# Layer-norm statistics of two graphs per instruction, softmax maxima of two heads subtracted on GpSimd, stores queued seven sets behind

## The edit

The four graphs' statistics of a norm come from two `bn_stats` instructions, each over two graphs whose elements are interleaved, so that what the instruction gives for its even and odd elements is one graph's count, mean and sum of squares each; `bn_aggr` and its step `moments` are gone, and GpSimd's `deviation` takes the sum of squares times 1/128 plus epsilon in one instruction. For units 0 and 1 (`ON_POOL`) GpSimd subtracts the maxima from the scores in SBUF ahead of the transpose, and TensorE's four matmuls for them are left out. The queue of loads and stores alternates, with a set's store seven sets behind the load. All four lists of part 2 are in a new order (those of ScalarE and VectorE are cut here).

```diff
--- before.py
+++ after.py
@@ -40,6 +40,7 @@
 EPS = 1e-5
 SLOPE = 0.2
 BIG = 5.0 * 2.0 ** 98
+ON_POOL = (0, 1)
 XS = (0, 1)
 ZS = (0, 1, 2, 3)
 NZ = len(ZS)
@@ -69,34 +70,36 @@
 
 
 POOL_ORDER = [
-    (3, "bias", 0), (4, "deviation", 1), (5, "deviation", 2), (4, "scale_x", 1), (4, "scale_x", 2),
-    (6, "deviation", 3), (2, "deviation", 0), (4, "scale_x", 3), (3, "residual", 0),
+    (3, "deviation", 1), (2, "subtract", 1), (4, "deviation", 2), (3, "scale_x", 1), (3, "scale_x", 2),
+    (5, "deviation", 3), (1, "deviation", 0), (3, "scale_x", 3), (1, "bias", 0), (2, "residual", 0),
+    (1, "subtract", 0),
 ]
 ACT_ORDER = [
...
 ]
 DVE_ORDER = [
...
 ]
 PE_ORDER = [
-    (3, "edge_scores", 3), (1, "transpose", 0), (4, "transpose_s", 1), (2, "mix_heads", 1), (1, "values", 0),
-    (2, "mix_heads", 2), (1, "transpose_s", 0), (2, "mix_heads", 3), (4, "scores", 5), (3, "transpose_p", 4),
-    (1, "scores", 0), (3, "mix", 1), (4, "transpose_p", 5), (1, "scores", 1), (1, "transpose_p", 0),
-    (1, "scores", 2), (4, "mix", 2), (1, "transpose_p", 1), (2, "transpose", 1), (1, "scores", 3),
-    (1, "transpose_p", 2), (2, "edge_scores", 0), (2, "edge_scores", 1), (1, "transpose_p", 3),
-    (3, "transpose", 2), (2, "edge_scores", 2), (1, "mix_heads", 0), (3, "values", 1),
+    (4, "edge_scores", 0), (5, "transpose", 2), (4, "edge_scores", 1), (5, "values", 1), (4, "edge_scores", 2),
+    (3, "transpose_p", 3), (4, "edge_scores", 3), (2, "transpose", 0), (3, "mix_heads", 0), (2, "values", 0),
+    (5, "transpose_s", 1), (3, "mix_heads", 1), (2, "transpose_s", 0), (3, "mix_heads", 2), (3, "mix_heads", 3),
+    (2, "scores", 0), (5, "scores", 5), (2, "scores", 1), (4, "transpose_p", 4), (2, "scores", 2),
+    (2, "transpose_p", 0), (4, "mix", 1), (5, "transpose_p", 5), (2, "scores", 3), (2, "transpose_p", 1),
+    (3, "transpose", 1), (5, "mix", 2), (2, "transpose_p", 2),
 ]
 OLDEST = 6
+LAG = 7
 
 
 def program(nc, x, adj, ggnn_w, w_ih, w_hh, b_ih, b_hh, gat_w, gat_b, gat_a, edge_a, one_w, one_a, out):
@@ -164,7 +167,6 @@
         own = sb("own", [R, W])
         c_rows = sb("c_rows", [R, 2])
         b_row = sb("b_row", [P, P])
-        eps = sb("eps", [P, G])
         minus_half = sb("minus_half", [P, G])
         tick = sb("tick", [P, 5 * NZ])
 
@@ -175,8 +177,7 @@
         typ_in = sb("typ_in", [P, NZ, W], I32)
         mask = sb("mask", [P, NZ, 2, W], BF16)
         of_type = sb("of_type", [P, NZ, K - 1, W], I16)
-        stats = sb("stats", [P, NZ, 4, G, 6])
-        mv = sb("mv", [P, NZ, 4, G, 2])
+        stats = sb("stats", [P, NZ, 4, G, 3])
         ve = sb("ve", [P, NZ, 4, G])
         rstd = sb("rstd", [P, NZ, 4, G])
         nmr = sb("nmr", [P, NZ, 4, G])
@@ -291,7 +292,6 @@
         typ_loaded = sems_z("typ_loaded")
         masks_ready = sem("masks_ready")
         first_stats = sem("first_stats")
-        first_moments = sem("first_moments")
         first_added = sem("first_added")
         first_rstd = sem("first_rstd")
         first_shift = sem("first_shift")
@@ -311,6 +311,7 @@
         edge_ready = sem("edge_ready")
         t_ready = sems_z("t_ready")
         top_ready = sems_z("top_ready")
+        sub_ready = sem("sub_ready")
         p_ready = sems_z("p_ready")
         st_ready = sems_z("st_ready")
         o_ready = sems_z("o_ready")
@@ -329,6 +330,9 @@
 
         def y2_graph(it, Z, g):
             return y_all[:, bass.ds(it * (NZ * W) + Z * W + g * P, P)]
+
+        def y2_set(it, Z):
+            return y_all[:, bass.ds(it * (NZ * W) + Z * W, W)]
 
         def graphs(dram, it, n):
 
@@ -412,16 +416,13 @@
 
             for X in XS:
                 sp.wait_ge(edges_ready[X], PAIRS)
-            for Z in ZS:
-                load_types(0, Z)
-            for it in range(1, SETS):
-                for Z in ZS:
-                    sp.wait_ge(masks_ready, sets(it - 1, Z))
-                    load_types(it, Z)
-                for Z in ZS:
-                    store_group(it - 1, Z)
-            for Z in ZS:
-                store_group(SETS - 1, Z)
+            for k in range(SETS * NZ + LAG):
+                if k < SETS * NZ:
+                    if k >= NZ:
+                        sp.wait_ge(masks_ready, k - NZ + 1)
+                    load_types(k // NZ, k % NZ)
+                if k >= LAG:
+                    store_group((k - LAG) // NZ, (k - LAG) % NZ)
             for Z in ZS:
                 sp.wait_ge(out_stored[Z], 16 * (SETS + 1))
 
@@ -432,7 +433,6 @@
             pool.wait_ge(const_pool, 1)
             nc.gpsimd.affine_select(out=ident[:, :], in_=ident[:, :], compare_op=ALU.is_equal, fill=0.0,
                                     base=0, pattern=[[-1, P]], channel_multiplier=1).then_inc(const_pool, 1)
-            nc.gpsimd.memset(eps[:, :], EPS)
             nc.gpsimd.memset(minus_half[:, :], -0.5).then_inc(const_pool, 1)
 
 
@@ -454,10 +454,10 @@
             def step(name, n, Z, it):
                 if name == "deviation":
                     if n == 0:
-                        pool.wait_ge(first_moments, sets(it, Z))
-                    else:
-                        pool.wait_ge(ln_dve[Z], at(it, 9, 3 * n - 1))
-                    nc.gpsimd.tensor_tensor(ve[:, Z, n, :], mv[:, Z, n, :, 1], eps[:, :],
+                        pool.wait_ge(first_stats, sets(it, Z))
+                    else:
+                        pool.wait_ge(ln_dve[Z], at(it, 6, 2 * n - 1))
+                    nc.gpsimd.tensor_scalar(ve[:, Z, n, :], stats[:, Z, n, :, 2], 1.0 / D, EPS, ALU.mult,
                                             ALU.add).then_inc(first_added if n == 0 else ln_pool[Z], 1)
                     if n == 0:
                         pool.wait_ge(first_added, sets(it, Z))
@@ -474,6 +474,11 @@
                     nc.gpsimd.tensor_tensor(g4(x3[:, Z, :]), g4(x1[:, Z, :]),
                                             b_row[:, :].unsqueeze(1).to_broadcast([P, G, P]),
                                             ALU.add).then_inc(y_ready[Z], 1)
+                elif name == "subtract":
+                    s = g4(score[:, Z, n % H, :])
+                    pool.wait_ge(top_ready[Z], at(it, U, n + 1))
+                    nc.gpsimd.tensor_tensor(s, s, top[:, Z, n, :].bitcast(F32).unsqueeze(2).to_broadcast([P, G, P]),
+                                            ALU.subtract).then_inc(sub_ready, 1)
                 elif name == "residual":
                     pool.wait_ge(y_ready[Z], at(it, 4, 1))
                     pool.wait_ge(divided[Z], at(it, 4, 2))
@@ -546,7 +551,7 @@
                 b0, b1 = zbank(Z)[:, 0, :], zbank(Z)[:, 1, :]
                 if name == "normalise":
                     if n:
-                        act.wait_ge(ln_dve[Z], at(it, 9, 3 * n))
+                        act.wait_ge(ln_dve[Z], at(it, 6, 2 * n))
                     else:
                         act.wait_ge(first_shift, sets(it, Z))
 
@@ -717,26 +722,17 @@
                 if name == "statistics":
                     if n:
                         dve.wait_ge(y_ready[Z], at(it, 4, n + 1))
-                    for g in range(G):
-                        src = (y2_graph(it, Z, g), x3[:, Z, cols(g)], y[:, Z, cols(g)], y[:, Z, cols(g)])[n]
-                        last = V.bn_stats(stats[:, Z, n, g, :], src)
+                    src = (y2_set(it, Z), x3[:, Z, :], y[:, Z, :], y[:, Z, :])[n]
+                    for pair in range(0, G, 2):
+                        both = g4(src)[:, pair:pair + 2, :].rearrange("p e d -> p d e")
+                        last = V.bn_stats(stats[:, Z, n, pair:pair + 2, :], both)
                     last.then_inc(ln_dve[Z] if n else first_stats, 1)
-                elif name == "moments":
-
-                    if n:
-                        dve.wait_ge(ln_dve[Z], at(it, 9, 3 * n - 2))
-                    else:
-                        dve.wait_ge(first_stats, sets(it, Z))
-                    V.memset(tick[:, (n + 1) * NZ + Z:(n + 1) * NZ + Z + 1], 0.0)
-                    for g in range(G):
-                        last = V.bn_aggr(mv[:, Z, n, g, :], stats[:, Z, n, g, :])
-                    last.then_inc(ln_dve[Z] if n else first_moments, 1)
                 elif name == "shift":
                     if n:
                         dve.wait_ge(ln_pool[Z], at(it, 6, 2 * n))
                     else:
                         dve.wait_ge(first_rstd, sets(it, Z))
-                    V.scalar_tensor_tensor(out=nmr[:, Z, n, :], in0=mv[:, Z, n, :, 0], scalar=-1.0, in1=rstd[:, Z, n, :],
+                    V.scalar_tensor_tensor(out=nmr[:, Z, n, :], in0=stats[:, Z, n, :, 1], scalar=-1.0, in1=rstd[:, Z, n, :],
                                            op0=ALU.mult, op1=ALU.mult).then_inc(ln_dve[Z] if n else first_shift, 1)
                 elif name == "masks":
 
@@ -924,19 +920,22 @@
                     mm(b0, sel_dst[:, h, :], s_own[:, Z, :], start=False, stop=False)
                     mm(b0, s_rows[:, Z, :], sel_src[:, h, :], start=False, stop=True).then_inc(u_ready[Z], 1)
```

(37 more changed lines are left out.)

## The program it belongs to

```python
def _layernorm(x, axis=-1, eps=1e-05):
    m = jnp.mean(x, axis=axis, keepdims=True)
    v = jnp.var(x, axis=axis, keepdims=True)
    return (x - m) / jnp.sqrt(v + eps)

# L0: three GRU steps, h = GRU(A^T (h W_l), h)          (A = adj != 0)
# L1: f = x W^T + b, four heads of 32 columns:
logits = leaky_relu(s_src[:, :, None, :] + s_dst[:, None, :, :], 0.2)
logits = jnp.where(adj_matrix[..., None] == 1, logits, -9e15)
probs = softmax(logits, axis=2)
out = jnp.einsum('bijh,bjhc->bihc', probs, f)
# L2: leaky((x * a_k) x^T) taken where adj == k + 1, softmax, times x
# L3: h = x W^T; leaky(f_i + f_j) where adj > 0, softmax, times h
x = _layernorm(x + L0(x, adj)); x = _layernorm(x + L1(x, adj))
x = _layernorm(x + L2(x, adj)); x = _layernorm(x + L3(x, adj))
```

## Baseline

| | us |
|---|---|
| median of 3 runs | 743.96 |
| lowest, highest | 740.7, 744.63 |
| span of the profiled execution (its own time 743.92) | 742.2 |
| TensorE busy in the span | 672.6 (91%) |
| VectorE busy | 558.1 (75%) |
| ScalarE busy | 497.8 (67%) |
| GpSimd busy | 233.0 (31%) |
| chain that ended last: PE / DVE / ACT / POOL | 62% / 15% / 14% / 5% |

### One profiled run, no edit

How to read it: one execution, slowest core, us unless ns; L and a number is a source line. 1 busy time by engine, 2 the same in 40 slices (tenths; PEclk the granted TensorE clock), 3 DMA queues, 4 the chain that set the end, 5 groups by cost and what they waited for, 6 DMA issues and landing times.

```text
span 742.2 us, 12091 instructions
## 1 busy us (share of the span) xinstructions
PE 672.6 (91%) x4282; PEld 568.8 (77%) x4313; DVE 558.1 (75%) x1591; ACT 497.8 (67%) x1035; POOL 233.0 (31%) x264
## 2 busy tenths in 40 slices
PE   5999999999999999728889999999999999999763
PEld 3777777777777777517789889988899888989752
DVE  5488888888888887752468888888788788887652
ACT  3576767777777676514466778777787877787542
POOL 0122222222222222210443435534445444455410
PEclk9999999999999999956699999999999999999985
DMA  5303030303030301000000000020000200000000
GB/s 124 86 0 86 1 86 0 86 2 86 1 85 1 86 16 41 1 14 15 0 16 15 3 14 16 15 73 15 2 16 15 72 15 1 15 15 16 15 15 28
DMA packets 45580, 22.48 MB, mean 30 GB/s; under 512 B 3152, under 2 KB 45520, under 8 KB 45520
## 3 DMA queue, kind: packets, MB, share of 16 engines
q1 hardware_dynamic: 44304, 21.70, 10.6%
q10 hardware_dynamic: 1216, 0.00, 0.1%
HBM read 17.51 MB, written 4.19 MB: 29 GB/s over the span
## 4 chain that ended last, share of the span: by engine, by line
PE 62%; DVE 15%; ACT 14%; POOL 5%; issue 2%; DMA 0%; SPq 0%; POOLq 0%; ACTq 0%; DVEq 0%
ACT x L557 6%; PE bank_a L835 6%; PE bank_b L835 6%; PE bank_a L837 5%; PE bank_a L836 4%; PE bank_b L837 4%; PE bank_b L836 4%; POOL rstd L466 4%; DVE nmr L739 2%; DVE top L777 2%; PE bank_b L841 2%; ACT score L588 2%; DVE y L792 2%; PE bank_a L841 2%; ACT prob_t L595 2%
## 5 line engine op out<-in xcount | busy, mean ns | idle before, releaser
L447 POOL TENSOR_TENSOR zh<-z_g,h_t 128x512 f32<-128x512 f32 x32 | 41.2, 1289 | 149.8 <-ACT z_g L532 149.8
L777 DVE TENSOR_REDUCE top<-score 128x4 fp32r<-128x512 f32 x96 | 64.8, 675 | 25.5 <-ACT score L588 24.8
L480 POOL TENSOR_TENSOR x<-x_t,x 128x512 f32<-128x512 f32 x16 | 25.0, 1563 | 146.2 <-DVE x_t L786 146.2
L466 POOL TENSOR_TENSOR rstd<-ve,minus_half 128x4 f32<-128x4 f32 x64 | 64.6, 1010 | 5.0
L520 ACT CAST h_hi<-h_t 128x512 fp32r<-128x512 f32 x32 | 19.8, 619 | 50.1 <-DVE h_t L692 50.1
L470 POOL TENSOR_TENSOR prob_t<-x_t,edge_a_c 128x512 f32<-128x512 f32 x48 | 49.3, 1040 | 10.0 <-ACT x_t L562 10.0
L447 POOL TENSOR_TENSOR zh<-z_g,x_t 128x512 f32<-128x512 f32 x16 | 20.6, 1288 | 98.5 <-ACT z_g L532 98.5
L460 POOL TENSOR_TENSOR ve<-mv,eps 128x4 f32<-128x4 f32 x64 | 12.8, 200 | 92.2 <-DVE mv L732 92.2
L588 ACT ACTIVATE score<-bank_a 128x512 f32<-128x512 f32 x40 | 23.7, 592 | 26.0 <-PE bank_a L925 25.9
L695 DVE TENSOR_TENSOR h_lo<-h_t,h_hi 128x512 fp32r<-128x512 f32 x32 | 22.2, 692 | 21.9 <-ACT h_hi L520 21.9
L588 ACT ACTIVATE score<-bank_b 128x512 f32<-128x512 f32 x40 | 23.7, 592 | 20.7 <-PE bank_b L925 20.7
(11 more groups left out here) (234 smaller groups left out, 2275.7 us busy)
## 6 DMA issues: line engine op xcount, KB each, us to landing
x_in<-in_x SPq DMA_DIRECT2D x8, 512.0 KB, 4.2
typ_in<-in_adj SPq DMA_DIRECT2D x8, 512.0 KB, 5.6
y_all<-in_x SPq DMA_DIRECT2D x8, 512.0 KB, 6.6
typ_in<-in_adj SPq DMA_DIRECT2D x16, 256.0 KB, 3.7
out_x<-score SPq DMA_DIRECT2D x16, 256.0 KB, 2.3
w_raw<-in_L_gnn_w_ih SPq DMA_DIRECT2D x1, 192.0 KB, 3.1
w_raw<-in_L_gnn_weight SPq DMA_DIRECT2D x1, 192.0 KB, 3.3
w_raw<-in_L_gnn_w_hh SPq DMA_DIRECT2D x1, 192.0 KB, 3.3
```

Of the source, the lines that this page charges most:

```text
L447: nc.gpsimd.tensor_tensor(zh[:, X, :], z_g[:, X, :], old[:, X, :], ALU.mult).then_inc(zh_ready[X], 1)
L466: nc.gpsimd.tensor_tensor(rstd[:, Z, n, :], ve[:, Z, n, :], minus_half[:, :], ALU.pow).then_inc(first_rstd if n == 0 else ln_pool[Z], 1)
L777: V.tensor_reduce(top[:, Z, n, :], g4(score[:, Z, n % H, :]), AX.X, ALU.max).then_inc(top_ready[Z], 1)
```

## Forecast, written ahead of the run

The prediction took TensorE to bound part 2: 744 us, less 16 us for its matmuls and 1 us for the norms in the drain, gave 727 us, with a range of 717 to 738 us.

## On the chip

Change in run time: +2.2%.

The kernel after the change takes 758.51 us (median of 4 runs, 757.99 to 761.46) beside 742.33 us of the kernel before on the same chip: ratio 1.0224, 95% interval 1.018 to 1.0269. It is 16 us slower where 17 us faster were forecast. The profiled execution has a span of 756.3 us for 742.2.

What follows compares the result with a forecast made beforehand.

Steps and rivals of the forecast that it cites:

- Part 2 is bound by TensorE; eight matmuls fewer in each of 16 sets give 16 us.: Part 2, steady beats: TensorE busy 48.37 of 50 us; dropping 32 matmul groups of 0.50 us saves 16 us.
- Work moved to GpSimd costs nothing unless TensorE comes to wait for it: Part 2, GpSimd: two added subtractions, some 3.1 us per beat of about 22 us, cost nothing while TensorE need not wait.
- hardly any wait: Part 2, transposes of heads 0 and 1: two or more other TensorE steps after their scores leave time for GpSimd's subtractions.
- The length of a subtraction, put at 1.56 us: GpSimd in part 2: each 128x512 subtraction was given its nearest row's time, 1.56 us, two for each set.
- The statistics pay only in the drain, 1 us.: VectorE's norms: the last set's three each lose an aggregation of 0.46 us in the drain, about 1 us in all.
- idle time of TensorE may come back larger with them: Part 2's new lists: part of TensorE's 3% idle time may go, or come back larger; no size given.
- The way to a slower kernel that was named: Part 2: GpSimd late for a transpose every beat, TensorE idle over 1.2 us more in 16 beats, about 748 us.

## Looking back

### Why the prediction was wrong

**The main cause.** A beat is the time from one set to the next in part 2. In the new lists three of a beat's four shifts (VectorE's instruction for minus mean times rstd, 128x4 elements, two SBUF inputs) start together with a 128x512 instruction of GpSimd and are held to its end: 1.00 us for 0.15. The kernel before has one shift held as long and one for 0.43 us. The shifts lie on the loop of waits that sets the beat, which went from 22.78 to 23.79 us. With nothing but a wait added, which keeps GpSimd from starting its wide instruction until the shift has ended, the shifts took 0.14 to 0.17 us, the beat 21.87 us, and the time fell from 758.51 to 740.86 us, more than all that the change had lost. With the shift written with one SBUF tensor input (four instructions, 0.58 us) it was 748.3 us, and the beat 22.52 us where the clock stayed full.

**"Part 2 is bound by TensorE; eight matmuls fewer in each of 16 sets give 16 us."** This is the step that failed first. With just these matmuls left out of the kernel before (the maxima computed and waited for, but not subtracted), the time fell by 2.6 us (742.73 to 740.14) and the steady beat not at all (22.8 us). 97% busy was read as "bound". But a busy share says that the engine is fed, and not that the others wait for it; with eight matmuls fewer TensorE's busy time in a beat fell from 22.0 to 21.4 us, and it sat idle for the difference. In the kernel before, the chain of waits in these very beats gives TensorE 6.4 of 22.8 us, and the rest to ScalarE, VectorE and GpSimd (power, a held shift of 1.00 us, normalisation). The chain's share over the whole span, 62%, hides this, as part 1 contributes to it. The bound was near all the same: with the statistics alone changed, in the old lists, the beat is 22.1 us and nearly all of its chain is TensorE's (18.7 us). Whether the eight matmuls would pay there was not tried.

**"Work moved to GpSimd costs nothing unless TensorE comes to wait for it", and "hardly any wait".** The first is wrong, as GpSimd's power (the instruction that makes rstd) stands on the same loop; the second holds for the new lists alone, where weight loads waited 6.2 us for subtractions in all of 385 to 700 us. The subtraction alone, in the old lists, cost 13.3 us (743.25 to 756.51), though TensorE's busy time in a beat fell by 0.6 us. The chain of that kernel passes a subtraction of 1.04 us that stands ahead of a norm's power on GpSimd, and a later shift is held for 0.84 us in place of 0.43; the transposes that wait 1.0 us each are beside it. In the new lists leaving the subtraction out made no difference that could be measured in the time (758.51 with, 758.46 without, its four runs from 750.87 to 761.35). The length of a subtraction, put at 1.56 us from the residual's row, was 1.04, as the page before had it for a scaling of the same shape.

**"The statistics pay only in the drain, 1 us."** Alone, in the old lists, they took the kernel from 743.25 to 731.54 us. They shorten VectorE's part of the same loop: its work in a beat falls from 18.7 to 16.6 us, and the beat from 22.8 to 22.1. Of the 12.0 us between the two profiled spans the drain has 1.2, about as forecast, and the twelve beats have 8.2. Of the 2.1 us of VectorE's work 0.6 are a hold that went: the last two shifts of a beat take 0.60 us for 1.21.

**The new lists had no term in the sum**, beyond a remark that idle time of TensorE may come back larger with them. They were read for one question, whether TensorE finds its subtraction done. What stands behind each power on GpSimd, and what stands ahead of the divisions on VectorE, was not asked. Without the subtraction, the new lists and the new order of stores cost 758.46 - 731.54 = 26.9 us. Of the two it is the lists that the trace speaks of; the order of stores was not tried alone, but in the kernel after, between 385 and 700 us, only one wait of 0.7 us ends with a store. Some of the 26.9 us is clock: in the profiled execution without the subtraction three of eleven steady beats ran at a granted clock of 0.93 and took 1.4 us longer each, and in the one with the statistics alone none did.

**The way to a slower kernel that was named** (GpSimd late for a transpose, 748 us) had the right engine and the wrong victim. It is VectorE that GpSimd delays, by holding it, and the kernel is 10 us beyond that time and 20 us above the range.

**What stays open.** The kernel with the added wait has the shortest beats of all (21.87 us), yet takes 740.86 us, and the one with the new statistics in the old lists 731.54 us. In the profiled execution with the wait two of eleven steady beats ran at a granted clock of 0.93, and the drain took 80.57 us where the other's took 75.50, 5.1 of the 6.3 us between the two spans. With the wait VectorE still sits idle for 33.1 us in 11 beats for the power ahead of the shifts, as in this list the shift comes ahead of independent divisions. Which of these costs how much was not isolated. The wait also takes away the holds that the kernel before has; that kernel with the same wait was not run, so how much of the 17.6 us undoes the change and how much is a gain of its own is not known.

### What to carry to other kernels

Before work is taken off the busiest engine of a software-pipelined kernel, follow the chain of waits through two steady beats: if it crosses engines and the busiest has a small part of it (here 6.4 of 22.8 us), the beat is a loop of latencies, and a busy share of 97% is no proof of a bound. In the lists of VectorE and GpSimd, look for small VectorE instructions with two SBUF inputs that are woken by GpSimd: here the next wide GpSimd instruction got in first and held them, and a wait on it, of 0.28 us, gave each shift 0.84 us back. When order and work change together, try the parts with the old order: here one part alone was worth 11.7 us, and the whole lost 16.

### What the runs showed of the hardware

A shift with two SBUF tensor inputs that starts 0.06 us behind a 128x512 instruction of GpSimd is held until that instruction ends (0.99 to 1.00 us for 0.14 to 0.17); written with one SBUF tensor input and a pointer scalar in SBUF it is not (0.19 to 0.22 us for each of its four instructions, never more, though the same GpSimd instructions ran beside it). VectorE's division, with one input in PSUM and one in SBUF, is not held either: in the kernel after four of them took 1.13 us at 578.63 us, beside a scaling on GpSimd, and 1.13 us at 574.18 us with none.

The granted clock of TensorE was 1.00 in every steady beat of the kernels before and after, but its mean was 0.93 in some whole beats of others: in six of eleven with the one-input shift, each 1.04 us longer (23.56 for 22.52), and in every third in the new lists without the subtraction (24.83 for 23.42). Six such beats are 6.2 us. What brings the fall on is not shown: the beats of 22.09 us with the statistics alone kept 1.00.

One `bn_stats` over 128x256 interleaved elements takes 0.42 us and one over 128x128 takes 0.28: a norm's two take 0.77 us, where four took 0.87 and the aggregation 0.46 more.
